# Last pass of a graph network: the order of plain sums and mask products within a block

### What does this kernel compute?

```python
A = adj - diag(adj)
node_support = concat([(A > 0) @ h, (A < 0) @ h], axis=1)   # mask products
edge_output = gru_cell(node_support, h, ...)
hw = h @ W
e_plus, e_minus = leaky_relu(scores of (A > 0) @ hw, (A < 0) @ hw)
att = softmax(where(A > 0, e_plus, where(A < 0, e_minus, NEG_INF)), axis=1)
edge_support = (att * A) @ hw                                # from the plain products A @ h
node_output = gru_cell(edge_support, h, ...)
x = x + d_edge * edge_output + d_node * node_output          # d = diag(adj)
```

### What does the change do?

Block 0 keeps its order on TensorE. In blocks 1 to 6 TensorE makes the plain products of all four units, turns `H3`, and then makes the mask products of all four units. On VectorE four pairs of a block's masks are made in the block before it, the fifth and sixth between `d1`, `d2` and `d3`, and pairs seven to sixteen, with two of the next block, in a row behind `d6` and `fold_rows`. Block 7 keeps its order on TensorE; its fifth and sixth pairs also lie between the steps.

```diff
@@ TensorE, pass2 @@
                     plain_products(k)
                     plain_products(k + 1)
-                    mask_products(k)
-                    mask_products(k + 1)
+                    if b == 0:
+                        mask_products(k)
+                        mask_products(k + 1)
+                        pe.wait_ge(rows_ready, 2 * NB)
                     plain_products(k + 2)
-                    if b == 0:
-                        pe.wait_ge(rows_ready, 2 * NB)
                     plain_products(k + 3)
                     if b > 0:
                         pe.wait_ge(t_ready, b)
                     else:
                         open_banks(4, 8)
                     turn_h3(b, 0)
+                    if b > 0:
+                        mask_products(k)
+                        mask_products(k + 1)
                     mask_products(k + 2)
                     mask_products(k + 3)
                     hidden_gates(b)
@@ VectorE, pass2 @@
                 masks(0, 0, 6)
                 tail2(NB - 1)
-                for b in range(NB):
+                masks(0, 6, 14)
+                fold_rows(0)
+                masks(0, 14, 19)
+                fold_masks(0)
+                masks(0, 19, 20)
+                for b in range(1, NB - 1):
                     t = slice((b - 1) * IT, b * IT)
-                    if b > 0:
-                        d1(b - 1, t, G4, IT)
-                        d2(b - 1, t, IT)
-                        d3(b - 1, G4, IT, False)
-                        d4(b - 1, G4, IT)
-                    masks(b, 6, 8)
-                    if b > 0:
-                        d5(b - 1, t, IT)
-                        d6(t, IT)
-                    masks(b, 8, 14)
-                    if b < NB - 1:
-                        fold_rows(b)
-                    masks(b, 14, 19)
+                    d1(b - 1, t, G4, IT)
+                    masks(b, 4, 5)
+                    d2(b - 1, t, IT)
+                    masks(b, 5, 6)
+                    d3(b - 1, G4, IT, False)
+                    d4(b - 1, G4, IT)
+                    d5(b - 1, t, IT)
+                    d6(t, IT)
+                    fold_rows(b)
+                    masks(b, 6, 18)
                     fold_masks(b)
-                    masks(b, 19, 22)
+                    masks(b, 18, 20)
+                b, t = NB - 1, slice((NB - 2) * IT, (NB - 1) * IT)
+                d1(b - 1, t, G4, IT)
+                masks(b, 4, 5)
+                d2(b - 1, t, IT)
+                masks(b, 5, 6)
+                d3(b - 1, G4, IT, False)
+                d4(b - 1, G4, IT)
+                masks(b, 6, 8)
+                d5(b - 1, t, IT)
+                d6(t, IT)
+                masks(b, 8, 16)
+                fold_masks(b)
```

### Where does the old version spend its time?

The page is one execution under the profiler, slowest core; times in us unless marked ns, Lnnn a source line. Parts: engine busy times, 40 slices in busy tenths (PEclk is TensorE's granted clock), DMA queues, the critical chain, the costliest instruction groups (busy, mean ns, idle before and its releaser), DMA issues.

```text
span 583.9 us, 6625 instructions
## 1 busy us (share of the span) xinstructions
PE 557.7 (96%) x2346; PEld 249.1 (43%) x2346; DVE 394.0 (67%) x778; ACT 222.9 (38%) x348; POOL 16.0 (3%) x46
## 2 busy tenths in 40 slices
PE   4999998999999999999999999999999999999991
PEld 1235433444344443344335433444545555454550
DVE  5799999991569663659873032747776878768775
ACT  5899748450083830449510000033123231322312
POOL 0000000000000000000000000000020101010100
PEclk9999999999999999999999999999999999999996
DMA  8999897989995006999999992187979879898000
GB/s 310 427 386 417 363 370 284 374 345 430 406 429 223 0 1 255 430 428 429 415 380 430 430 427 121 25 354 283 391 315 382 314 296 380 322 384 323 34 10 10
DMA packets 14102, 180.01 MB, mean 308 GB/s; under 512 B 1648, under 2 KB 1776, under 8 KB 3568
## 3 DMA queue, kind: packets, MB, share of 16 engines
q1 hardware_dynamic: 13680, 178.48, 75.5%
q0 software_dynamic: 384, 1.05, 0.5%
HBM read 178.48 MB, written 1.05 MB: 307 GB/s over the span
## 4 chain that ended last, share of the span: by engine, by line
PE 75%; DVE 15%; ACT 6%; DVEq 1%; issue 1%; DMA 1%; POOL 0%; ACTq 0%
PE PS L381 23%; PE PS L495 19%; PE PS L437 14%; PE PS L508 10%; DVE tally L827 9%; ACT H_buf L621 3%; PE PS L373 2%; PE PS L468 2%; ACT pos L633 1%; PE PS L342 1%; PE PS L345 1%; PE PS L475 1%; DVE tally L825 1%; PE PS L483 1%; DVEq L823 1%
## 5 line engine op out<-in xcount | busy, mean ns | idle before, releaser
L381 PE MATMUL PS<-ring,H_buf 128*128 128x512 f32 x448 | 195.3, 594 | 0.0
L827 DVE SCALAR_TENSOR_TENSOR tally<-ring,tally 128x2048 bf16<-128x2048 f32 x56 | 128.4, 2292 | 4.5
L381 PEld LDWEIGHTS PS<-ring,H_buf 128*128 128x128 f32 x448 | 84.2, 190 | 105.6 <-issue 105.5
L633 ACT ACTIVATE pos<-ring 128x2048 fp32r<-128x2048 f32 x64 | 122.3, 1911 | 5.8 <-DMA ring<-in_at 0.7
L495 PE MATMUL PS<-ring,H_buf 128*64 128x512 f32 x512 | 113.8, 596 | 0.3 <-issue 0.3
L437 PE MATMUL PS<-ring,H_buf 128*64 128x512 f32 x384 | 84.4, 594 | 0.0
L926 DVE TENSOR_SCALAR pos<-ring 128x1024 fp32r<-128x1024 f32 x128 | 79.8, 686 | 5.3 <-issue 3.5
L495 PEld LDWEIGHTS PS<-ring,H_buf 128*64 128x64 f32 x512 | 35.3, 137 | 68.6 <-issue 68.6
L508 PE MATMUL PS<-pos,H3HL 128*128 128x512 f32 x256 | 63.5, 399 | 0.6 <-DVE pos L926 0.6
L508 PEld LDWEIGHTS PS<-pos,H3HL 128*128 128x128 f32 x256 | 46.6, 188 | 18.6 <-issue 7.9
L437 PEld LDWEIGHTS PS<-ring,H_buf 128*64 128x64 f32 x384 | 26.8, 137 | 52.3 <-issue 52.0
(11 more groups left out here) (128 smaller groups left out, 357.0 us busy)
## 6 DMA issues: line engine op xcount, KB each, us to landing
ring<-in_at SPq DMA_DIRECT2D x82, 2048.0 KB, 11.0
ring<-in_at SPq DMA_DIRECT2D x8, 512.0 KB, 8.4
out<-X POOLq DMA_DIRECT2D x8, 128.0 KB, 5.1
W<-in_weights SPq DMA_DIRECT2D x1, 1012.0 KB, 20.8
X<-in_x SPq DMA_DIRECT2D x2, 256.0 KB, 3.2
X<-in_x SPq DMA_DIRECT2D x1, 512.0 KB, 8.7
T<-in_biases SPq DMA_DIRECT2D x1, 225.0 KB, 22.4
```

The costliest lines, as they stand in the source:

```text
L381: ins = pe.matmul(PS[:, bank, :], H_buf[:, u * UC + q, (0, D)[k - 1]:(2 * D, 3 * D)[k - 1]], ring[:, slot, q, :], start=first and q == 0, ...
L633: nc.scalar.activation(pos[:, 0:4, :], ring[:, uses[n][3], h * 4:h * 4 + 4, :], ACT.Sign, accum_out=sgn_col[:, at_ + h:at_ + h + 1]).then_ ...
L827: ins = dve.scalar_tensor_tensor(tally4[:], A, 0.0, tally4[:], ALU.is_gt, ALU.add)
```

### How long did it take before?

| | before |
|---|---|
| median of three runs | 587.25 us |
| profiled execution, own time | 586.03 us |
| its span | 583.9 us |
| mean granted TensorE clock | 0.992 |
| PE (TensorE matmul) busy | 557.7 us, 96% |
| PEld (weight loads) busy | 249.1 us, 43% |
| DVE (VectorE) busy | 394.0 us, 67% |
| ACT (ScalarE) busy | 222.9 us, 38% |
| DMA mean rate | 308 GB/s |
| L495, plain products | 512 records, 113.8 us busy |
| L508, mask products | 256 records, 63.5 us busy |
| L926, masks on VectorE | 128 records, 79.8 us busy |

### What did the forecast say?

TensorE was taken to bound the kernel where the change acts. Late masks and exposed handover and weight load, 6 x 0.45 = 2.7 us, gave a forecast of 589.8 us from 587.25, between 587.7 and 591.6.

### Faster or slower?

Change in run time: +0.21%.

The changed kernel took 587.97 us (median of 20 runs) beside 586.59 us for the kernel before (20 runs in the same comparison). The ratio is 1.0021, with a 95% interval of 1.0014 to 1.0028: slower by 0.2%, about 1.2 us. That is the direction of the forecast and half of its size (587.25 to 589.8, 2.55 us). The forecast started from 587.25 us, the median of three runs, which lies 0.66 us above the median of twenty, so growths are compared here and not times. The chance of 0.67 was given to slower by over 0.3%; the measured 0.2% falls in the band that had 0.27.

A forecast was written before the change was run, and what follows sets the result against it.

The forecast's parts named there:

- the band that had 0.27: Outcome class of the prediction: kernel time within 0.3% of before, chance 0.27; faster by over 0.3% had 0.06.
- TensorE bounds the last pass, and no product is removed: Blocks 2 to 6: all pieces are gapless TensorE work; the change only moves 16 mask products behind the sums' second half.
- VectorE eats up the lead of six pairs and comes late: Late masks: VectorE at 0.62 us a pair against TensorE's 0.48 finishes the tenth 0.25 us late.
- The wait adds 0.45 us a block: Sixteenth mask pair: 0.25 us lateness plus exposed handover and weight load, about 0.45 us a block, 2.7 us over six.
- Longer runs of sums give nothing: Joined sums: no gain in the main forecast; one switch fewer between product kinds, 0.1 us a block, only as counter-case.
- the case for "not slower": Handover and weight load stay hidden, one switch fewer gives 0.1 us a block: 6 x 0.15 = 0.9 us, 588.1 us.
- The first six pairs stand ready: Start of the mask products: six pairs fill the mask buffer in time, gate steps ending some 5 us before the sums.
- The fold of the masks, the ring and the pairs between the gate steps cost nothing: Fold fits behind 1.49 us of hidden gates, transfers run well ahead of later-freed ring slots, pairs fill ScalarE waits: no cost.

### Why the direction was right and the size wrong

**The main cause.** Forecast was a growth of 2.55 us; by the ratio of the runs it was about 1.2 us. The change is slower because TensorE, in blocks 1 to 6, waits for masks at the end of its run of 32 mask products, from the twelfth of sixteen pairs on. VectorE starts the last ten pairs of a block 1.71 us behind the end of the sums, since the fold of the sums stands in front of them, and needs 0.60 us a pair where TensorE needs 0.45. The run takes 8.18 us. With the late masks written only in their first 64 of 512 columns, and nothing else changed, the run took 7.48 us and the kernel ran at 0.995 (0.9933 to 0.9966) of the time before. So the waits cost 0.70 us a block, 4.2 us over six. With all masks made in full and the fold alone moved behind them, the row of masks began 1.14 us behind the sums and the run took 7.6 us in five of the six blocks: most of the 0.70 us is the fold's place. (In that order the last gates waited for VectorE instead, which is why the place of the next block's pairs matters too; see below.) The longer runs on TensorE give back 0.42 us a block, 2.5 us: 0.16 on the sums and 0.26 on the mask products. The rest, 0.28 us a block or 1.7 us in the traces, is the loss; by the ratio of the runs (1.0021, 1.0014 to 1.0028) it is 0.8 to 1.6 us.

**TensorE bounds the last pass, and no product is removed: right.** Its pieces follow each other without a gap through blocks 2 to 6 before and after, and the products are as many.

**VectorE eats up the lead of six pairs and comes late: right.** The prediction had the first late mask at 1.72 us behind the sums and the tenth done at 7.92 us. The trace of the changed kernel has the first at 436.40 - 434.69 = 1.71 us, and the last pair's mask, made from 441.84 in 0.68 us, done 7.83 us behind; the weights for it are loaded from 442.57, 7.88 us behind.

**The wait adds 0.45 us a block: right as the growth of the run, wrong as the price of the wait.** The prediction added a lateness of 0.25 us and some 0.2 us for handover and weight load, which stood in no row. The mask products grew from 3.85 + 3.89 to 8.18 us, by 0.44. The prediction took 3.87 / 16 = 0.241 us for the time of a mask product. That average holds a start cost: weight loads in a run are 0.223 us apart, and 32 products with ready masks took 7.48 us, not 7.74. So TensorE wanted the last pair earlier than the prediction had it, the waits cost 0.70 us, and 0.26 of that was what the long run had saved. The error did not reach the sum, because the end of the run is set by VectorE's last pair and not by TensorE's rate. The sum itself was a little loose: 6 x 0.45 = 2.7 us, but the forecast of 589.8 us is 2.55 above 587.25.

**Longer runs of sums give nothing: this is the step that failed.** The gain from joining them was left at zero and named only in the case for "not slower", as one switch fewer between kinds of product, with 0.1 us a block. The sums measured 13.88 us in one run against 2 x 7.02 in two, 0.16 us a block less, 6 x 0.16 = 1.0 us. The chain of waits of the kernel before already held it:

```profile
369.79 5.30 PE PS L495 x24
406.06 7.02 PE PS L495 x32
556.14 3.58 PE PS L495 x16
```

That is (7.02 - 3.58) / 16 = 0.215 us a record and 0.14 us for the run, and the 24 records fit it. With the measured 0.16 us the sum is 6 x (0.44 - 0.16) = 1.7 us, which is what the traces differ by over the six blocks. The case for "not slower" had 0.9 us and came nearer to the 1.2 us of the runs, but not by its mechanism: handover and weight load did not stay hidden. When the mask run was broken in two by the turn of `H3`, with the short masks and the same instructions, six blocks took 150.08 us in place of 147.59. Breaking a run thus costs time although no mask is late: 0.26 us a block on the mask products and 0.15 on the turn, which took 0.59 us between them and 0.44 behind the sums. The gain on the sums holds here because the turn stayed right behind them.

The Trainium skill, "TensorE: Matmul & The Clock Gate", section "Step-by-step: what each phase is for", says that the drain of one matmul overlaps the fill of the next in a stream and that an isolated one cannot hide it. The runs have a cost of that form, 0.215 us for each record of sums in a run and 0.14 us once per run. But the pieces of a block follow each other without a gap, and no run shows whether a change of kind leaves a drain uncovered or a weight load in the open, so what the start cost consists of stays open.

**The first six pairs stand ready: right, with less room than was said.** The prediction let the gate steps end some 5 us before the sums, as in the old order, where the first mask products stood between the two halves of the sums. In the changed kernel the sums of block 2 end at 434.69 and VectorE's steps at 432.91, 1.8 us before. It was enough.

**The fold of the masks, the ring and the pairs between the gate steps cost nothing: right.** The gates behind the mask products took 1.49 + 0.65 + 0.66 us in both kernels. No sum waited for a transfer, since the 64 records took 13.88 us in every block. The pairs between the gate steps alone, in the old order of TensorE, left six blocks at 150.09 us (150.08 before).

**What the start of VectorE's row is worth.** With the fold of the sums moved behind the sixteenth pair, and the next block's pairs behind both folds, VectorE's row starts once TensorE is done with the first pair, 1.14 us behind the sums. The mask run fell from 8.18 to 7.6 us in five of six blocks, and the kernel took 585.61 us, 0.9984 of the time before (0.9972 to 0.9996), with TensorE's order as in the changed kernel. With two pairs of the next block left between the folds the mask run was as short, but the kernel took 587.19 us, 1.0018 (1.0004 to 1.0031): the mask products ended sooner, and the last gates then waited 0.4 us for the second fold.

Between traces and runs a difference of some tenths of a us stays unexplained: blocks 1 to 6 differ by 1.7 us, the medians by 1.4, and the ratio makes it 1.2. Each trace is one execution, and the start of block 1, ahead of what changed, lay anywhere from 395.06 to 397.12 us in the seven traces; the lengths of the blocks are the steadier measure.

### What carries over to other kernels?

Do not divide the length of a short run of matmuls by its count: fit length against count from runs of different sizes, and price the joining or breaking of runs from the fixed part, together with the pieces that stand at their borders. Where a slower engine feeds a faster one through a small buffer, find when the slower one may start and when its last piece is done; that last piece sets the end, and an operation in front of the row, such as a fold that nobody needs yet, delays it (here the row began 0.57 us earlier without the fold, and the run ended 0.6 us sooner). After moving such an operation, look at who waits behind it at its new place.

### What did the runs show that I had not expected?

In the kernel with both folds ahead of the next block's masks, one block of six had a mask run of 7.97 us in place of 7.6. There GpSimd cleared a diagonal while VectorE made the late masks, as the timeline of that block shows:

```profile
435.07 6.49 DVE L929 TENSOR_SCALAR pos<-ring 128x1024 fp32r<-128x1024 f32 x10 [1.70 <-PE PS L508]
435.10 2.90 POOL L311 TENSOR_SCALAR_AFFINE_SELECT ring<-ring 128x128 f32<-128x128 f32 x4 [26.71 <-DMA ring<-in_at]
```

Ten pairs took 6.49 us, and 6.11 us in the next block, where GpSimd was idle. GpSimd's four instructions took 740 to 818 ns each, and 294 to 298 ns in the block before, where VectorE made no masks beside them at the time. Block 2 of the kernel with the late fold of the sums shows the same, smaller: four clears in 1.92 us, ten pairs in 6.31 us, 6.11 to 6.12 in the other blocks. The Trainium skill, "GPSIMD Engine Reference", section "Specifications", lists GpSimd's SBUF interfaces as shared with VectorE, with contention when VectorE runs in a 2-port mode or reads two SBUF inputs. The trace agrees that both were slower side by side, VectorE's row by 0.38 us; it does not show in which mode VectorE ran. No run moved the clear to test this alone.
